# When GpSimd may issue its embedding gathers: an opening held back and paced by TensorE's cycles, with two due times for a field of four gathers

## The chip, the cores and the metric

One NeuronCore of a Trainium2 chip runs the whole kernel as one program. The metric is device time in microseconds (us) per execution. The engines run in parallel, each from its own queue in order: TensorE (PE; its weight loads are PEld), VectorE (DVE), ScalarE (ACT), GpSimd (POOL) and SyncE (SP, which here only issues transfers). They wait for each other by semaphores.

## The reference, cut to what matters

For each of 2048 samples, 40 table rows of 32 floats are looked up; every pair of fields gives one bilinear value, and a three-layer tower turns the 780 values and 16 dense ones into one number.

```
e = stack([tbl_f[ids[:, f]] for f in range(40)], axis=1)        # (2048, 40, 32)
z = einsum('bpd,pde,bpe->bp', e[:, iidx], bilinear, e[:, jidx]) # 780 pairs
h = relu(concat([z, dense_ctx]) @ W_top1 + b_top1)              # 512
h = relu(h @ W_top2 + b_top2)                                   # 256
y = h @ W_top3                                                  # (2048, 1)
```

## The kernel before, in words

The samples are cut into five blocks of 256, 512, 512, 512 and 256 (`ROWS`). The fields are cut into ten chunks of four, taken from the last chunk to the first (`CHUNK_OF_STEP`). A block's 50 pairs of chunks (units) are worked off in **cycles** of TensorE: one unit of 512 samples per cycle, or up to two units of 256. Block 0 has cycles 0 to 24, then come three times 50 cycles, and block 4 has cycles 175 to 199 (`FIRST_CYCLE`).

In cycle `g` TensorE does, in this order: `project(g + 1)` (bilinear matrices times the rows of one chunk, into PSUM, L833 and L842), `sum_up(g - 1)` (L858: the products that VectorE made, summed over the 32 dimensions; its last matmul raises the semaphore `summed`, so `summed` reaches k at the end of the L858 matmuls of cycle k), pieces of other work (`look`, L779, and `mlp`, L888, of an earlier block), and the **turns** of that cycle. VectorE multiplies each projection by the other chunk's rows (L730, L712, L714, L718).

Fields reach SBUF in two ways. Fourteen fields with small tables can be looked up by one-hot matmuls (`look`; VectorE makes the one-hots, L694). All others are **gathered**: GpSimd issues one indirect transfer for each field and each tile of 128 samples (L498, 128 rows of 128 bytes, 16 KB). There are 430 of them, issued in one fixed order (`TURNS`, and within a turn its fields and tiles). A turn (L802 for four fields, L806 for fewer) waits until all gathers of its chunk have landed, transposes them into PSUM, and ScalarE copies them to where `project` reads them. In block 0 a turn is done two cycles before the first cycle of its chunk, later three (and that cycle's `project` runs one cycle early). Slots for gathered rows are seven turns deep (`R_SLOTS`), so the gathers may run well ahead.

What sets how far ahead is a table of **due** values: before a field's gathers GpSimd waits for `summed` to reach `DUE`. In the kernel before, `due` spreads the fields of a block evenly over its cycles, 0.8 block ahead (`LEAD`). The first 56 gathers have a due value of 0, that is no wait.

The transfers of SP that matter here: the bilinear matrices (`load_W`), the small tables (`load_tab`) and the indices broadcast for the one-hots (`load_wide`). They run on the same 16 DMA engines as the gathers.

Of the kernel before, what the change touches and what calls it, by code (L numbers as in the profile page):

```python
# [12 lines left out]
P = 128  # L13
# [8 lines left out]
ROWS = [256, 512, 512, 512, 256]  # L22
OFF = [sum(ROWS[:o]) for o in range(len(ROWS))]
BLOCKS = len(ROWS)
# [49 lines left out]
CYCLES, FIRST_CYCLE = [], []  # L74
# [135 lines left out]
JOB = {job: n for n, job in enumerate(JOBS)}  # L210
# [7 lines left out]
TURN_AT = {g: [] for g in range(-2, G)}  # L218
# [22 lines left out]
    TWIN_AT[min(_mix, max(turn_cycle(_o, _a + 1), TWIN_CYCLE[_n - 1] + 1 if _n else -2))].append(_n)  # L241


LEAD = 0.8
GATHER_ORDER = [[(c, f) for oo, c in TURNS if oo == o for f in GATHERED[(o, c)]] for o in range(BLOCKS)]


def due(o, c, f):
    at = o + GATHER_ORDER[o].index((c, f)) / len(GATHER_ORDER[o]) - LEAD
    b = int(at)  # L250
    return int(FIRST_CYCLE[b] + (at - b) * (FIRST_CYCLE[b + 1] - FIRST_CYCLE[b])) if at > 0 else 0


DUE = {(o, c, f): due(o, c, f) for o in range(BLOCKS) for c, f in GATHER_ORDER[o]}
assert all(at + 6 <= g or at == 0 for (o, c, f), at in DUE.items() for g in TURN_AT if (o, c) in TURN_AT[g])


U_SLOTS = 3
# [20 lines left out]
def dlrm_tower(nc, dense_ctx, ids, tables, W_top1, b_top1, W_top2, b_top2, W_top3, bil, out):  # L279
    with ExitStack() as ctx:  # L280
# [6 lines left out]
        def sem(name):  # L287
            return ctx.enter_context(nc.semaphore(name))
# [64 lines left out]
        U_made, multiplied, summed = sem("U_made"), sem("multiplied"), sem("summed")  # L353
        z_kept, z_read = sem("z_kept"), sem("z_read")
        mlp_full, misc_kept = sem("mlp_full"), sem("misc_kept")
# [124 lines left out]
        @block.gpsimd  # L480
        def _(pool):
            nc.gpsimd.memset(ident[:], 0.0).then_inc(ident_made, 1)
            nc.gpsimd.iota(row_of_i[:], pattern=[[1, KC]], base=0, channel_multiplier=KC).then_inc(row_of_made, 1)
            pool.wait_ge(ident_made, 1)
            nc.gpsimd.affine_select(out=ident[:], in_=ident[:], compare_op=ALU.not_equal, fill=1.0, base=0,
                                    pattern=[[-1, P]], channel_multiplier=1).then_inc(ident_made, 1)
            pool.wait_ge(ids_loaded, 16)
            for n, (o, c) in enumerate(TURNS):
                if n >= R_SLOTS:
                    pool.wait_ge(turned, n - R_SLOTS + 1)  # L490
                for f in GATHERED[(o, c)]:
                    field = CF * CHUNK_OF_STEP[c] + f
                    if DUE[(o, c, f)]:
                        pool.wait_ge(summed, DUE[(o, c, f)])
                    if n == FIRST_TURN[1] and f == GATHERED[(o, c)][0]:
                        pool.wait_ge(ids_rest_loaded, 16)
                    for t in range(ROWS[o] // P):
                        nc.gpsimd.indirect_dma_start(  # L498
                            out=rows[:, n % R_SLOTS, t, f, :], out_offset=None, in_=tables[field][:, :],
                            in_offset=bass.IndirectOffsetOnAxis(  # L500
                                ap=idx[:, OFF[o] // P + t, field:field + 1], axis=0),
                        ).then_inc(gathered[n % R_SLOTS], 16)

        @block.scalar
        def _(act):
# [26 lines left out]
            def keep_turn(o, c):  # L532
                n, N = TURN[(o, c)], ROWS[o]
                at = 2 * (U_USE[("turn", o, c)] % U_SLOTS)
                J = CHUNK_OF_STEP[c]
                if free_of(o, J):
                    act.wait_ge(multiplied, free_of(o, J))
                act.wait_ge(turned, n + 1)
                for _, lo, hi in pieces([CF * J + f for f in GATHERED[(o, c)]]):
                    last = nc.scalar.activation(x_of(o, J)[lo * DIM:hi * DIM, :], U[lo * DIM:hi * DIM, at, 0:N],  # L540
                                                ACT.Copy)
                last.then_inc(turn_kept, 1)
# [422 lines left out]
```

## Time and profile before

| | |
|---|---|
| median of 3 runs | 762.37 us (761.96 to 764.04) |
| the profiled execution | 762.65 us, of which its span is 760.9 us |
| TensorE | busy 730.4 us, 96% of the span |
| GpSimd | busy 428.6 us, 430 gathers, the last one starts at 660.4 us |
| VectorE | busy 582.9 us, 77% |
| granted TensorE clock | 0.982 over the span |

The times of instructions count from the span's start. A gather's time on POOL is the time to issue it; its landing shows only where TensorE waits for it. "Turn 0" is the first turn that TensorE does, and so on; gathers are counted from 1 in the order of issue.

### The profile page before, as it was taken

Reading aid. Unit: us, or ns where it says so; the run is one execution under the profiler, and the core shown is the slowest. Engines: PE = TensorE matmul, PEld = TensorE weight load, DVE = VectorE, ACT = ScalarE, POOL = GpSimd, SP = SyncE. Lnnn points to the kernel's source line nnn. Section 1 sums busy time; section 2 is a strip of 40 time slices with the busy share of each in tenths; the row PEclk is TensorE's granted clock in tenths of the full one; section 3 lists DMA queues with packets and bytes.
Section 4 is the critical chain, followed back from the end, with each engine's and each line's share of the span. In section 5 each row is a group of like instructions: output and inputs, shape, how many; then the busy total and the mean of one; then the engine's idle time right before and its main releaser. Section 6 shows DMA issues by size and latency. Waiting matters only on the chain.

```text
span 760.9 us, 18595 instructions
## 1 busy us (share of the span) xinstructions
PE 730.4 (96%) x8058; PEld 291.5 (38%) x8058; DVE 582.9 (77%) x701; ACT 199.2 (26%) x362; POOL 428.6 (56%) x437
## 2 busy tenths in 40 slices
PE   4589899999999999999999999999999999999998
PEld 3245555433333333333232334323233344454445
DVE  5468988788898997687697888688698897575650
ACT  5233232521303132323113132331213113221211
POOL 7777777777777777777777775553232333300000
PEclk9699999999999999999999999999999999999999
DMA  4567440201012111202002110200001000000000
GB/s 97 105 110 103 88 95 14 43 14 35 14 16 38 22 26 16 41 14 34 15 14 42 14 33 12 27 10 17 7 6 21 6 17 8 9 2 1 3 2 2
DMA packets 62572, 22.69 MB, mean 30 GB/s; under 512 B 45283, under 2 KB 61677, under 8 KB 62490
## 3 DMA queue, kind: packets, MB, share of 16 engines
q1 hardware_dynamic: 48702, 14.37, 8.7%
q0 software_dynamic: 13760, 7.07, 8.0%
q8 instruction: 63, 1.03, 0.6%
q14 instruction: 19, 0.16, 0.1%
q10 hardware_dynamic: 28, 0.06, 0.0%
HBM read 21.40 MB, written 0.07 MB: 28 GB/s over the span
## 4 chain that ended last, share of the span: by engine, by line
PE 91%; POOL 3%; DVE 3%; issue 2%; DMA 1%; ACT 0%; DVEq 0%
PE U L833 29%; PE bank_z L858 26%; PE misc L888 15%; PE misc L779 12%; PE U L842 4%; POOL rows L498 3%; PE U L806 2%; PE U L888 2%; DVE prod L730 2%; PE U L802 1%; DMA rows<-in_tbl,idx 1%; DVE ones L694 1%; PE bank_z L866 0%; DMA idx<-in_ids 0%; ACT x_T L540 0%
## 5 line engine op out<-in xcount | busy, mean ns | idle before, releaser
L498 POOL DMA_INDIRECT rows<-in_tbl,idx x430 | 427.8, 995 | 232.1 <-issue 117.6
L730 DVE TENSOR_TENSOR prod<-U,x_T 128x1024 f32<-128x1024 f32 (+1 forms) x314 | 342.6, 1128 | 67.3 <-PE U L833 63.2
L858 PE MATMUL bank_z<-prod,select 128*32 128x512 f32 (+1 forms) x2000 | 216.8, 523 | 0.0
L833 PE MATMUL U<-x_T,W 32*128 32x512 f32 (+1 forms) x1440 | 193.0, 552 | 9.6 <-ACT x_T L540 5.4
L694 DVE TENSOR_SCALAR ones<-idx_wide,row_of 125x2048 bf16<-125x2048 f16 (+3 forms) x180 | 107.4, 627 | 28.8 <-PE misc L779 19.4
L779 PE MATMUL misc<-ones,tabs 125*32 125x512 bf16 (+1 forms) x1890 | 121.4, 357 | 0.0
L730 DVE TENSOR_TENSOR prod<-U,x_look 128x1024 f32<-128x1024 f32 (+1 forms) x90 | 88.1, 1004 | 39.6 <-PE U L833 38.2
L833 PEld LDWEIGHTS U<-x_T,W 32*128 32x128 f32 x1440 | 75.4, 187 | 98.1 <-DVE prod L730 49.9
L888 PE MATMUL misc<-z,W 128*32 128x512 f32 (+1 forms) x952 | 100.4, 530 | 0.0
L858 PEld LDWEIGHTS bank_z<-prod,select 128*32 128x32 f32 x2000 | 45.5, 109 | 141.8 <-issue 94.7
L779 PEld LDWEIGHTS misc<-ones,tabs 125*32 125x32 bf16 x1890 | 64.6, 101 | 74.0 <-issue 40.8
L540 ACT ACTIVATE x_T<-U 32x512 f32<-32x512 f32 (+5 forms) x52 | 26.7, 514 | 181.4 <-PE U L802 122.9
L529 ACT ACTIVATE z<-bank_z 128x512 f32<-128x512 f32 (+1 forms) x35 | 17.9, 512 | 152.5 <-PE bank_z L858 139.9
L833 PE MATMUL U<-x_look,W 32*128 32x512 f32 (+1 forms) x360 | 52.6, 548 | 0.2 <-DVE prod L730 0.2
L888 PEld LDWEIGHTS misc<-z,W 128*32 128x32 f32 x952 | 30.8, 110 | 54.4 <-issue 47.6
L567 ACT ACTIVATE x_twin<-x_T 32x512 f32<-32x512 f32 (+1 forms) x80 | 43.4, 542 | 2.7 <-DVE prod L718 1.6
L888 PE MATMUL misc<-h,W 128*32 128x512 f32 (+3 forms) x272 | 34.4, 539 | 0.0
L842 PE MATMUL U<-x_twin,W 32*64 32x512 f32 (+1 forms) x200 | 33.1, 535 | 0.0
L549 ACT ACTIVATE x_look<-misc 128x512 f32<-128x512 f32 (+5 forms) x15 | 7.6, 506 | 80.2 <-PE misc L779 80.1
L833 PEld LDWEIGHTS U<-x_look,W 32*128 32x128 f32 x360 | 20.4, 185 | 20.2 <-DVE prod L730 10.0
L584 ACT ACTIVATE h<-misc,b 128x512 f32<-128x512 f32 (+1 forms) x17 | 10.6, 624 | 64.9 <-PE misc L888 64.9
L842 PE MATMUL U<-x_T,W 32*64 32x512 f32 (+1 forms) x160 | 27.2, 531 | 0.0
(71 smaller groups left out, 288.7 us busy)
## 6 DMA issues: line engine op xcount, KB each, us to landing
rows<-in_tbl,idx POOLq DMA_INDIRECT x430
idx_wide<-idx_rows SPq DMA_DIRECT2D x6, 500.0 KB
idx_wide<-idx_rows SPq DMA_DIRECT2D x6, 375.0 KB
idx_wide<-idx_rows SPq DMA_DIRECT2D x3, 187.5 KB
W<-in_W_top SPq DMA_DIRECT2D x35, 2.0 KB
W<-_L_rec_bilinear_matrices SPq DMA_DIRECT2D x4, 128.0 KB
W<-in_W_top SPq DMA_DIRECT2D x1, 512.0 KB
idx_wide<-idx_rows SPq DMA_DIRECT2D x2, 250.0 KB
```

Source lines behind the costliest of these rows:

```text
L498: nc.gpsimd.indirect_dma_start(out=rows[:, n % R_SLOTS, t, f, :], out_offset=None, in_=tables[field][:, :], in_offset=bass.IndirectOffsetO ...
L529: nc.scalar.activation(z[:, at % Z_SLOTS, 0:ROWS[o]], bank_z[:, 0:ROWS[o]], ACT.Copy).then_inc(z_kept, 1)
L540: last = nc.scalar.activation(x_of(o, J)[lo * DIM:hi * DIM, :], U[lo * DIM:hi * DIM, at, 0:N], ACT.Copy)
L567: nc.scalar.activation(x_twin[r * DIM:(r + 1) * DIM, 1, 0:N], x_of(o, a + 1)[(CF - 1 - r) * DIM:(CF - r) * DIM, :], ACT.Copy)
L694: nc.vector.tensor_scalar(ones[:, n % ONES, 0:len(fs), 0:N], idx_wide[job % 2][:, 0:len(fs), 0:N], row_of[0:KP, k:k + 1], None, ALU.is_equ ...
L730: last = nc.vector.tensor_tensor(to[:, :, m * N:(m + n) * N].rearrange("p r (m n) -> p r m n", m=n), U[:, at:at + 2, m * N:(m + n) * N].re ...
L779: last = nc.tensor.matmul(misc[f * DIM:(f + 1) * DIM, 0:N], tabs[0:KP, LOOKED.index(field), part, k * DIM:(k + 1) * DIM], ones[:, n % ONES ...
L806: last = nc.tensor.matmul(U[f * DIM:(f + 1) * DIM, at, t * P:(t + 1) * P], rows[:, n % R_SLOTS, t, f, :], ident[:], start=True, stop=True, ...
L833: last = nc.tensor.matmul(U[:, at + r % 2, m * N:(m + 1) * N], W[row, at_W:at_W + P], x_of(o, a)[row, :], start=True, stop=True, skip_grou ...
L842: last = nc.tensor.matmul(U[side * P // 2:(side + 1) * P // 2, at + r % 2, m * N:(m + 1) * N], W[row, at_W + side * P // 2:at_W + (side + ...
L858: last = nc.tensor.matmul(bank_z[r * DIM:(r + 1) * DIM, 0:N], sel, prod[:, (2 * g + r // 2) % P_SLOTS, r % 2, m * N:(m + 1) * N], start=(k ...
L888: last = nc.tensor.matmul(res, lhs, rhs, start=(t == 0), stop=(t == depth - 1), skip_group_check=True)
```

## The change: two waits and another table of due values

The table `DUE` gets an entry for every two tiles (`STEP`) of a field rather than one for each field, so in a block of 512 samples a field's four gathers are two pairs, each with its own wait; in a block of 256 a field is one pair. The values come from `due_times`: the first 24 gathers (`FREE`) are due at 0, the next eight at 1, those from the 33rd on (`HELD`) at a pace of 3.3 gathers in a cycle from cycle 2 in block 0 (`OPENING`) and later at the rate at which a block uses them up; and none later than `SOON` = 4 cycles ahead of the turn, or 2 cycles in block 0, at the earliest 1. And the second turn's gathers wait until the first look-up is in SBUF (`misc_kept`).

```diff
-LEAD = 0.8
...
-def due(o, c, f):
-    at = o + GATHER_ORDER[o].index((c, f)) / len(GATHER_ORDER[o]) - LEAD
-    b = int(at)
-    return int(FIRST_CYCLE[b] + (at - b) * (FIRST_CYCLE[b + 1] - FIRST_CYCLE[b])) if at > 0 else 0
-
-
-DUE = {(o, c, f): due(o, c, f) for o in range(BLOCKS) for c, f in GATHER_ORDER[o]}
...
+FREE, HELD, OPENING, SOON, STEP = 24, 32, 3.3, 4, 2
...
+def due_times():
+    due, n, at = {}, 0, 2.0
+    for o in range(BLOCKS):
+        steady = ROWS[o] // P * len(GATHER_ORDER[o]) / (FIRST_CYCLE[o + 1] - FIRST_CYCLE[o])
+        for c, f in GATHER_ORDER[o]:
+            turned_at = next(g for g in TURN_AT if (o, c) in TURN_AT[g])
+            for t in range(0, ROWS[o] // P, STEP):
+                wanted = int(at) if n >= HELD else 1 if n >= FREE else 0
+                due[(o, c, f, t)] = min(wanted, turned_at - SOON if o else max(turned_at - 2, 1))
+                n += min(STEP, ROWS[o] // P)
+                if n > HELD:
+                    at += min(STEP, ROWS[o] // P) / (OPENING if at < FIRST_CYCLE[1] else steady)
+    return due
+
+
+DUE = due_times()
...
+                if n == 1:
+
+                    pool.wait_ge(misc_kept, JOB[("look", 0, 0)] + 1)
                 for f in GATHERED[(o, c)]:
                     field = CF * CHUNK_OF_STEP[c] + f
-                    if DUE[(o, c, f)]:
-                        pool.wait_ge(summed, DUE[(o, c, f)])
...
                     for t in range(ROWS[o] // P):
+                        if DUE.get((o, c, f, t)):
+                            pool.wait_ge(summed, DUE[(o, c, f, t)])
                         nc.gpsimd.indirect_dma_start(
```

The due values that follow from both tables, for the turns that the prediction speaks of:

| turn | stands in cycle | its gathers | due before | due after |
|---|---|---|---|---|
| 0 | -2 | 1 to 8 | 0 | 0 |
| 1 | -1 | 9 to 16 | 0 | 0, and the look-up's wait |
| 2 | 0 | 17 to 24 | 0 | 0 |
| 3 | 2 | 25 to 32 | 0 | 1 |
| 4 | 4 | 33 to 40 | 0 | 2 |
| 5 | 7 | 41 to 48 | 0 | 4 and 5 (from the 43rd) |
| 6 | 10 | 49 to 56 | 0 | 6, 7, 8 (from the 53rd) |
| 7 | 14 | 57 to 64 | 1 to 3 | 9 to 11 |
| 9 (block 1) | 22 | 67 to 82 | 4 to 7 | 12 to 16 |
| 13 | 34 | 107 to 122 | 14 to 17 | 24 to 30 |
| 14 | 40 | 123 to 138 | 18 to 21 | 31 to 36 |
| 15 | 46 | 139 to 150 | 22 to 24 | 39 to 42 |
| 18 (block 2) | 72 | 171 to 186 | 35 to 40 | 54 to 61 |

## Rows read from the trace of the kernel before

**Rows 1.** The page: busy time by engine in 40 equal slices of the span.

```profile
PE   4589899999999999999999999999999999999998
...
POOL 7777777777777777777777775553232333300000
```

**Rows 2.** Waits of TensorE over the span: who for whom, us in total, times, longest.

```profile
PE U L802 <- DMA rows<-in_tbl,idx: 6.7, 2, 4.1
PE U L833 <- ACT x_T L540: 5.4, 6, 3.0
```

**Rows 3.** Timeline of POOL, the gathers: start, duration, idle before and its end.

```profile
14.34 0.94 POOL L498 DMA_INDIRECT rows<-in_tbl,idx  x1 [0.30 <-issue]
...
23.12 0.94 POOL L498 DMA_INDIRECT rows<-in_tbl,idx  x1 [0.30 <-issue]
...
33.60 0.94 POOL L498 DMA_INDIRECT rows<-in_tbl,idx  x1 [0.30 <-issue]
34.85 0.95 POOL L498 DMA_INDIRECT rows<-in_tbl,idx  x1 [0.30 <-issue]
...
44.05 0.94 POOL L498 DMA_INDIRECT rows<-in_tbl,idx  x1 [0.30 <-issue]
...
54.86 0.94 POOL L498 DMA_INDIRECT rows<-in_tbl,idx  x1 [0.30 <-issue]
...
71.65 0.94 POOL L498 DMA_INDIRECT rows<-in_tbl,idx  x1 [0.30 <-issue]
...
162.20 1.03 POOL L498 DMA_INDIRECT rows<-in_tbl,idx  x1 [0.30 <-issue]
...
183.37 0.94 POOL L498 DMA_INDIRECT rows<-in_tbl,idx  x1 [0.30 <-issue]
...
198.34 0.95 POOL L498 DMA_INDIRECT rows<-in_tbl,idx  x1 [0.30 <-issue]
```

**Rows 4.** Timeline of TensorE: the turns (L802, L806) and four sums (L858).

```profile
29.29 0.66 PE L802 MATMUL U<-ident,rows 128*128 128x128 f32 x2 [4.09 <-DMA rows<-in_tbl,idx]
...
39.69 0.41 PE L802 MATMUL U<-ident,rows 128*128 128x128 f32 x2 [2.56 <-DMA rows<-in_tbl,idx]
...
42.61 1.57 PE L858 MATMUL bank_z<-prod,select 128*32 128x256 f32 x16
...
51.05 0.44 PE L802 MATMUL U<-ident,rows 128*128 128x128 f32 x2
...
60.74 0.44 PE L802 MATMUL U<-ident,rows 128*128 128x128 f32 x2
...
64.15 1.94 PE L858 MATMUL bank_z<-prod,select 128*32 128x256 f32 x16
...
75.70 0.44 PE L802 MATMUL U<-ident,rows 128*128 128x128 f32 x2
...
79.96 1.07 PE L858 MATMUL bank_z<-prod,select 128*32 128x256 f32 x16
...
119.93 1.93 PE L858 MATMUL bank_z<-prod,select 128*32 128x256 f32 x16
...
169.95 0.66 PE L802 MATMUL U<-ident,rows 128*128 128x128 f32 x4
...
189.67 0.66 PE L802 MATMUL U<-ident,rows 128*128 128x128 f32 x4
...
207.36 1.06 PE L806 MATMUL U<-ident,rows 128*32 128x128 f32 x24
```

**Rows 5.** Timeline of ACT: the first look-up's copy, which raises `misc_kept` to 1.

```profile
18.40 0.38 ACT L549 ACTIVATE x_look<-misc 128x256 f32<-128x256 f32 x1 [2.79 <-PE misc L779]
```

**Rows 6.** The chain of work that ended last, up to 80 us: start and length.

```profile
33.60 5.95 DMA rows<-in_tbl,idx
```

**Rows 7.** DMA issues of SP by size: count, KB each, median us to landing.

```profile
W<-_L_rec_bilinear_matrices SPq DMA_DIRECT2D x30, 4.0 KB, 2.2
```

**Rows 8.** Stretch 118 to 122 us: busy PE, PEld, DVE, ACT, POOL, then PEclk, DMA share, GB/s.

```profile
118.00:122.00 4.00, 4.00 (x36) 1.64 (x36) 3.24 (x6) 0.00 (x0) 3.09 (x4) 0.60 0.09 16
```

More of the change, by code:

```diff
@@ L241 @@
     TWIN_AT[min(_mix, max(turn_cycle(_o, _a + 1), TWIN_CYCLE[_n - 1] + 1 if _n else -2))].append(_n)
-LEAD = 0.8
+FREE, HELD, OPENING, SOON, STEP = 24, 32, 3.3, 4, 2
 GATHER_ORDER = [[(c, f) for oo, c in TURNS if oo == o for f in GATHERED[(o, c)]] for o in range(BLOCKS)]
-def due(o, c, f):
-    at = o + GATHER_ORDER[o].index((c, f)) / len(GATHER_ORDER[o]) - LEAD
-    b = int(at)
-    return int(FIRST_CYCLE[b] + (at - b) * (FIRST_CYCLE[b + 1] - FIRST_CYCLE[b])) if at > 0 else 0
-DUE = {(o, c, f): due(o, c, f) for o in range(BLOCKS) for c, f in GATHER_ORDER[o]}
-assert all(at + 6 <= g or at == 0 for (o, c, f), at in DUE.items() for g in TURN_AT if (o, c) in TURN_AT[g])
+def due_times():
[12 more added lines that the diff above has]
+DUE = due_times()
 U_SLOTS = 3
```

## The prediction, made before the changed kernel was run

> **What bounds the kernel now.** I read the page first, then the waits of TensorE, then the timelines of POOL and of TensorE side by side, and last the chain of waits in the opening. The page shows two engines near their limit, in different parts of the span [rows 1]. TensorE is busy nine tenths or more from the sixth to the 39th slice: nothing can be won in there, and whatever makes it wait is added to the end. GpSimd stands at seven tenths for twenty slices, some 380 us. That is not idling: a gather takes 0.94 us and the next follows 0.30 us later, so with gathers alone, back to back, POOL shows no more. For half of the kernel GpSimd is as full as it can be, and a pause there is made good only if there is slack behind it.
>
> TensorE waits for gathered rows 6.7 us in all, in two waits [rows 2]. These are turns 1 and 2, at 29.29 and 39.69 us, after idle times of 4.09 and 2.56 us [rows 4]. The chain of waits goes from turn 2 back over 5.95 us of landing to the 24th gather at 33.60 us [rows 6], and from there gather by gather to the start of the span. So the opening is set by the rate at which POOL issues.
>
> How much slack POOL has later comes from setting each turn against its last gather [rows 3, 4]: turn 3 starts 7.0 us after its last gather was issued (51.05 less 44.05), turn 4 5.9 us (60.74 less 54.86), turn 13 7.75 us (169.95 less 162.20), turn 14 6.3 us (189.67 less 183.37), turn 15 9.0 us (207.36 less 198.34). Landing has to fit into that. So 190 us into the span the gathers are still only just in time.
>
> **Prices that the sum needs.** *Spacing.* Neighbours stand 1.25 us apart (34.85 less 33.60); over a long stretch, from the 53rd (71.65) to the 138th gather (183.37), it is 111.7 us for 85 steps, 1.31 us each [rows 3]. *Landing* of a gather of 16 KB, counted from its start: at most 5.95 us [rows 6]; for the short end the nearest row is a load of 4 KB by SP, 2.2 us [rows 7]. For the 16th and the 24th gather, which run among the large opening loads, I take the middle, 4.0 us; later 3.0 us, nearer to the short end, since turns 4 and 14 found their rows in time at 5.9 and 6.3 us.
>
> The Trainium skill's page DMA: Bandwidth & Descriptors, section Anatomy of one DMA — SWDGE (gpsimd) path, gives about 2.0 us fixed per transfer and the bytes at 436 GB/s, by which I estimate 2.04 us for a gather. The 5.95 us of the chain is nearly three times that, so the measured row decides for the opening; with 2.04 us all through, the sum below would come out at about 774 us.
>
> **The change part by part.**
>
> *The hold at turn 1.* The ninth gather, now at 14.34, waits for the first look-up's copy, which ends at 18.40 + 0.38 = 18.78 [rows 5]; with a hand-over of 0.1 us that is 4.5 us later. Nothing pulls this copy forward: it waits for TensorE's look-up matmuls. Behind the held instruction stand all later gathers. The 24th moves from 33.60 to 38.1 and lands at 42.1. TensorE's own way to turn 2 is shorter: the 16th lands at 23.12 + 4.5 + 4.0 = 31.6, 2.3 to 2.4 us after 29.29, and turn 2 had 2.56 us of idle time ahead of it, so TensorE would be there at 39.5. Turn 2 goes to 42.2: **2.5 us late** (bounds 0.7 and 4.4, by landing).
>
> *The hold at the 25th gather (due 1).* `summed` reaches 1 at the end of the first sum, 42.61 + 1.57 = 44.18, which is 4.5 us behind turn 2 [rows 4]. With turn 2 at 42.2 that is 46.7, and the 25th gather starts at 46.8 and not at 34.85: 12 us later. The rest of turns 3 and 4 follows without a further wait, since `summed` is 2 long before the 33rd. The 32nd starts 9.2 us after the 25th, the 40th 20.0 us after it (44.05 and 54.86 less 34.85), so at 56.0 and 66.8, and they land at 59.0 and 69.8. Turn 3, now at 51.05, is 8.1 us late; from there TensorE's own way to turn 4 is 9.7 us, to 68.8, and the rows come at 69.8. Turn 4 stands at 69.9 and not 60.74: **9.1 us late** (bounds 6.5 and 13.9, with landing at 2.2 or 5.95 us throughout).
>
> *The pace in cycles 4 to 11.* The 43rd to 48th gathers wait for `summed` 5, the sum that ends at 64.15 + 1.94 = 66.09, or 5.35 us behind turn 4. Five steps of 1.25 us and 3.0 us of landing put the last rows 14.6 us behind turn 4; TensorE needs 15.0 us to get there (75.70 less 60.74). No loss, up to 2.6 us at a landing of 5.95. The 53rd waits for `summed` 8, which comes at 79.96 + 1.07 + 9.1 = 90.1; it starts at 90.2 and not at 71.65, so POOL is now **18.6 us late** while TensorE is 9.1 us late. From here on POOL is back to back again: up to the 138th gather the due values (9 to 36) are passed before POOL comes to them.
>
> *What is late next.* The 18.6 us meet the thin slack of turns 13 and 14. The 122nd gather goes from 162.20 to 180.8 and lands at 183.8; TensorE would be at turn 13 at 169.95 + 9.1 = 179.1. The 138th goes from 183.37 to 202.0 and lands at 205.0, against 189.67 now: turn 14 is **15.3 us late**. In short, the end is late by POOL's delay, 18.6, less the 6.3 us of slack, plus 3.0 us of landing. Turn 15 then finds its rows: 198.34 + 18.6 + 3.0 = 219.9, against 207.36 + 15.3 = 222.7.
>
> *After that.* The due values keep the last gathers of a turn four cycles ahead (`SOON`). Four cycles are some 12 us (from turn 14 to 15, 17.7 us for six [rows 4]); the most that wait for one such value are six gathers, 5 x 1.31 + 3.0 = 9.6 us. So I put the later blocks at nothing. If a cycle there were 20% shorter, it would cost up to 1 us for each turn.
>
> *The second due time in a field* and the waits themselves: about twice as many waits in GpSimd's queue. The first 56 gathers have none before, later ones have, and both show 0.30 us between neighbours [rows 3], so a wait that is met costs nothing that can be seen. Splitting a field can win nothing where rows are never early enough.
>
> *The clock.* From 118 to 122 us the granted clock is 0.60 [rows 8], partly at 1.2 rather than 2.4 GHz, and the sum inside it takes 1.93 us where the one at 79.96 takes 1.07 [rows 4]. A stall of TensorE can bring such a stretch, 0.9 us or somewhat more. Those after turns 3 and 13 lie under the next wait for rows; I count none and leave it to the range.
>
> *Sum.* 762.65 us for the profiled execution, plus 15.3: 777.95; the median stands 0.28 us below it, so 777.7 us.
>
> **Rivals.**
>
> *A: POOL makes up its delay.* If the steps above 1.25 us come from transfers that the change keeps apart, 85 steps lose 0.06 us each, 5.5 us. Turn 14 is then 9.8 us late, hardly more than turn 4 at 9.1: 772 us. With short landing also, the bound of the opening is left, 6.5 us: 769. For it: most gathers take 0.94 us. Against it: the DMA engines are nearly empty behind 118 us (share 0.09 [rows 8]) and the long steps go on.
>
> *B: faster.* The held gathers leave the DMA engines to the loads of the opening, and turns 1 and 2 lose their waits of 6.65 us; 756 us. The Trainium skill, DMA: Bandwidth & Descriptors, section Queues, rings and completion order, says that a DMA engine alternates between its queues packet by packet, which would let held gathers speed up the loads of SP; no row here separates it. It decides for faster only if turn 3 isn't late, that is if its last gather starts by 51.05 - 2.2 = 48.8, its first by 39.6, and so the first sum ends 4.6 us before 44.18. But the 24th gather can't land before 38.1 + 2.2 = 40.3.
>
> *C: no change.* The delay of turns 3 and 4 is given back: VectorE does its work on tables during the stall, and cycles 3 to 7, some 5 us each (51.05 to 75.70), run faster afterwards. Full recovery would leave 762. Against it: VectorE's queue is in order, its products wait for projections of rows that haven't come, and POOL's pace hangs on the same cycles.
>
> *D: heavier.* Landing near 6 us all through makes turn 4 13.9 us late, turn 5 16.5, POOL 26.0 and turn 14 25.7: 788 us.
>
> **How the numbers follow.** The forecast has 0.58, with its own range of 774 to 785 (landing between 2.2 and some 5 us); A 0.25 (768 to 774), B 0.06, C 0.05, D 0.06. The forecast and A together hold 0.83, so the range is 768 to 785. A measurement of this kernel can tell about 0.3%, 2.3 us. Faster 0.06 (B), within 0.3% 0.05 (C), slower 0.89.
>
> **What would show it.** Right: POOL idle from about 13.5 to 18.8 us and from about 39 to 46, TensorE waiting for rows at turns 3 and 4, the 53rd gather near 90 us, and waits for rows again at turns 13 and 14, near 184 and 205 us, none after. Wrong: turn 3 without a wait of 5 us or more; a step of the later gathers near 1.25 us with no wait at turns 13 and 14 (then A); waits for rows in blocks 2 to 4 (then `SOON` is too short, and the time lies above).

## The result and the profile after

The changed kernel takes 780.72 us (median of 10 runs, 780.08 to 784.37) where the kernel before takes 762.17 us (10 runs, 759.15 to 765.27). The ratio is 1.025, 95% interval 1.023 to 1.027: slower by 18.6 us. The forecast was 777.7 us with a range of 768 to 785, and slower. The profiled execution of the changed kernel takes 783.36 us with a span of 781.6 us, 20.7 us above that of before; it lies 2.6 us above its own median, so the trace shows some 2 us more than the runs do.

Three lines of the page, the span in 40 slices (they answer to [rows 1]; PEclk is the granted clock in tenths):

```profile
PE   4466899997999999999999999999999999999998
POOL 5735577777767666655557565655567565400000
PEclk9677899999999999999999999999999999999999
```

TensorE's dip in the opening is deeper and the tenth slice, around 190 us, has a new dent of 7. GpSimd shows gaps in the first slices and then runs at seven tenths up to some 200 us: it goes back to back there, as it did before the change. Its fives and sixes behind that are the new pace in the later blocks; TensorE has no wait for rows there.

TensorE's waits for gathered rows, against 6.7 us in two waits in [rows 2]:

```profile
PE U L815 <- DMA rows<-in_tbl,idx: 25.6, 6, 6.9
```

The timeline of POOL (answers to [rows 3]; start, duration, and the idle time before with what ended it): the 9th, 24th, 25th, 32nd, 40th, 41st, 53rd, 122nd and 138th gather.

```profile
18.93 0.94 POOL L511 DMA_INDIRECT rows<-in_tbl,idx  x1 [4.84 <-ACT x_look L562]
...
38.45 0.94 POOL L511 DMA_INDIRECT rows<-in_tbl,idx  x1 [0.30 <-issue]
49.34 0.95 POOL L511 DMA_INDIRECT rows<-in_tbl,idx  x1 [9.94 <-PE bank_z L871]
...
59.02 1.02 POOL L511 DMA_INDIRECT rows<-in_tbl,idx  x1 [0.30 <-issue]
...
69.08 0.94 POOL L511 DMA_INDIRECT rows<-in_tbl,idx  x1 [0.30 <-issue]
74.15 0.94 POOL L511 DMA_INDIRECT rows<-in_tbl,idx  x1 [4.12 <-PE bank_z L871]
...
97.65 0.95 POOL L511 DMA_INDIRECT rows<-in_tbl,idx  x1 [4.50 <-PE bank_z L871]
...
187.65 1.22 POOL L511 DMA_INDIRECT rows<-in_tbl,idx  x1 [0.30 <-issue]
...
208.46 0.94 POOL L511 DMA_INDIRECT rows<-in_tbl,idx  x1 [0.30 <-issue]
```

The pauses stand where the diff put them: 4.84 us ahead of turn 1's gathers, 9.94 us ahead of the 25th, and more where the pace binds (4.12 us at the 41st and 4.50 at the 53rd, and, not shown here, 3.18 at the 43rd and 1.23 at the 51st). Between the 53rd and the 138th there is none. The 53rd is 26.0 us later than in [rows 3]. From there to the 138th it is 110.8 us for 85 steps, 1.30 us each; before it was 1.31. GpSimd did not get faster.

The timeline of TensorE (answers to [rows 4]): turns 1 and 2, the first sum, turns 3, 4 and 5, the sum of cycle 8 that lets the 53rd gather go, turns 6, 13 and 14.

```profile
31.33 0.66 PE L815 MATMUL U<-ident,rows 128*128 128x128 f32 x2 [6.15 <-DMA rows<-in_tbl,idx]
...
43.93 0.66 PE L815 MATMUL U<-ident,rows 128*128 128x128 f32 x2 [6.33 <-DMA rows<-in_tbl,idx]
...
47.10 1.94 PE L871 MATMUL bank_z<-prod,select 128*32 128x256 f32 x16
...
63.55 0.66 PE L815 MATMUL U<-ident,rows 128*128 128x128 f32 x2 [6.95 <-DMA rows<-in_tbl,idx]
...
74.76 0.44 PE L815 MATMUL U<-ident,rows 128*128 128x128 f32 x2
...
93.04 0.41 PE L815 MATMUL U<-ident,rows 128*128 128x128 f32 x2 [1.73 <-DMA rows<-in_tbl,idx]
...
95.42 1.94 PE L871 MATMUL bank_z<-prod,select 128*32 128x256 f32 x16
...
105.72 0.44 PE L815 MATMUL U<-ident,rows 128*128 128x128 f32 x2
...
190.34 1.09 PE L815 MATMUL U<-ident,rows 128*128 128x128 f32 x4 [4.23 <-DMA rows<-in_tbl,idx]
...
211.10 0.63 PE L815 MATMUL U<-ident,rows 128*128 128x128 f32 x4 [0.67 <-DVE prod L743]
```

Turn 6 of the kernel before, from the same view of its trace:

```profile
89.50 0.44 PE L802 MATMUL U<-ident,rows 128*128 128x128 f32 x2
```

Against the kernel before, turn 2 is 4.2 us late, turn 3 12.5, turn 4 14.0, turn 5 17.3, turn 6 16.2, turn 13 20.4 and turn 14 21.4. Behind turn 14 nothing is added: the span is 20.7 us longer. The waits of TensorE behind turn 13 are for VectorE, not for rows.

How long a gather takes to land, from the chain of work that ended last in the changed kernel (start, length), and beside it the same stretches with the granted clock as the third number from the right and the DMA share as the second (the view can show a share above 1):

```profile
38.45 5.34 DMA rows<-in_tbl,idx
...
59.02 4.39 DMA rows<-in_tbl,idx
...
86.24 6.66 DMA rows<-in_tbl,idx
...
187.65 2.56 DMA rows<-in_tbl,idx
```

```profile
38.40:43.90 5.50, 0.00 (x0) 0.00 (x0) 3.24 (x6) 0.00 (x0) 0.94 (x1) 0.64 0.73 129
59.00:63.50 4.50, 0.00 (x0) 0.00 (x0) 0.35 (x1) 0.00 (x0) 3.56 (x4) 0.66 1.47 151
86.20:93.00 6.80, 5.11 (x67) 2.31 (x59) 6.80 (x11) 0.75 (x2) 4.61 (x5) 0.89 0.62 116
187.60:190.30 2.70, 0.00 (x0) 0.00 (x0) 0.46 (x1) 0.00 (x0) 2.16 (x2) 0.97 0.07 12
```

Where the DMA engines are nearly idle (0.07) a gather lands 2.56 us after its start; in the three stretches with a share of 0.6 and more it takes 4.4 to 6.7 us. The two don't go in step: 4.39 us stands beside 1.47, and 6.66 us beside 0.62. The granted clock is 0.64 and 0.66 in the first two of these stalls.

### The profile page after: what moved, and what is told of

Read it like the earlier page. It is cut to its first block, busy times and chain, and to the rows that moved or that the text cites. A ratio compares the mean times of both kernels' runs of the same rounds, so it can differ in the third digit from the quotient of the medians.

```text
span 781.6 us, 18595 instructions
## 1 busy us (share of the span) xinstructions
PE 731.5 (94%) x8058; PEld 290.6 (37%) x8058; DVE 581.9 (74%) x701; ACT 199.2 (25%) x362; POOL 426.9 (55%) x437
## 4 chain that ended last, share of the span: by engine, by line
PE 84%; POOL 6%; issue 3%; DMA 3%; DVE 2%; ACT 2%; DVEq 0%; POOLq 0%
PE U L846 26%; PE bank_z L871 24%; PE misc L901 14%; PE misc L792 11%; POOL rows L511 6%; PE U L855 3%; DMA rows<-in_tbl,idx 2%; PE U L901 2%; PE U L815 2%; PE U L819 2%; DVE prod L743 1%; DVE ones L707 0%; ACT W L614 0%; PE bank_z L879 0%; ACT x_T L553 0%
## 5 line engine op out<-in xcount | busy, mean ns | idle before, releaser
L846 PE MATMUL U<-x_T,W 32*128 32x512 f32 (+1 forms) x1440 | 189.9, 560 | 9.7 <-ACT x_T L553 5.7
L792 PE MATMUL misc<-ones,tabs 125*32 125x512 bf16 (+1 forms) x1890 | 123.0, 360 | 0.0
L846 PEld LDWEIGHTS U<-x_T,W 32*128 32x128 f32 x1440 | 73.1, 189 | 95.8 <-DVE prod L743 50.5
L815 PE MATMUL U<-ident,rows 128*128 128x128 f32 x72 | 14.1, 309 | 26.3 <-DMA rows<-in_tbl,idx 25.6
L846 PEld LDWEIGHTS U<-x_look,W 32*128 32x128 f32 x360 | 20.8, 185 | 20.6 <-issue 10.9
```

What stands on the lines that cost most here:

```text
L792: last = nc.tensor.matmul(misc[f * DIM:(f + 1) * DIM, 0:N], tabs[0:KP, LOOKED.index(field), part, k * DIM:(k + 1) * DIM], ones[:, n % ONES ...
L815: last = nc.tensor.transpose(U[:, at, t * P:(t + 1) * P], rows[:, n % R_SLOTS, t].rearrange("p f d -> p (f d)"), ident[:])
L846: last = nc.tensor.matmul(U[:, at + r % 2, m * N:(m + 1) * N], W[row, at_W:at_W + P], x_of(o, a)[row, :], start=True, stop=True, skip_grou ...
```

## The experiments

The theory to be tested (Q): GpSimd's queue is short of time for the first 200 us, a pause in it travels, and what the pause costs is decided where the slack behind it is thinnest. The rivals: L, the hold helps SP's loads and pays for itself; O, only the opening counts and the pace from the 41st gather on doesn't; S, more waits and later due times cost by themselves.

**One hold taken away: `no_hold`.**

```diff
-                if n == 1:
-                    pool.wait_ge(misc_kept, JOB[("look", 0, 0)] + 1)
```

> The changed kernel without the wait at turn 1; the due values stay. Theory Q (a pause in GpSimd's queue travels through all later gathers, and the end is late by the larger of two: the delay of turns 3 to 5, or GpSimd's delay at the 138th gather less the slack of turn 14): the 24th gather starts at 33.6 us as before, the first sum ends at 44.2, the 25th gather starts near 44.5 instead of 49.3, and everything behind it is some 4.8 us earlier than in the changed kernel: 776 us (775 to 777.5). Theory L (the hold keeps the DMA engines free for SP's loads and so pays for itself): no gain, 780 us or more.

Measured: 774.61 us, ratio to before 1.0159 (1.0123 to 1.0196), 6 us below the changed kernel; 0.4 us under the range of Q. The 25th gather, from POOL's timeline of this run, against 49.34 us:

```profile
44.45 0.94 POOL L508 DMA_INDIRECT rows<-in_tbl,idx  x1 [10.00 <-PE bank_z L868]
```

It starts where Q put it, and the same pause of 10 us stands ahead of it. L falls: without the hold the kernel is faster. The gain beyond the 4.8 us that Q expected is made at turn 3. Two landings from the chain of this run, at turns 3 and 13, and from the timelines the 53rd gather, turn 6 and turn 13:

```profile
53.94 2.52 DMA rows<-in_tbl,idx
...
179.55 2.50 DMA rows<-in_tbl,idx
```

```profile
89.43 0.95 POOL L508 DMA_INDIRECT rows<-in_tbl,idx  x1 [3.41 <-PE bank_z L868]
```

```profile
97.47 0.44 PE L812 MATMUL U<-ident,rows 128*128 128x128 f32 x2
...
182.18 1.09 PE L812 MATMUL U<-ident,rows 128*128 128x128 f32 x4 [4.18 <-DMA rows<-in_tbl,idx]
```

Turn 3's last gather lands in 2.52 us, with a DMA share of 0.15 beside it, where the changed kernel needed 4.39 us, and turn 3 comes 7.0 us earlier than there. Turn 13 still waits 4.18 us for its rows.

**The other hold and the opening's pace taken away: `free56`.**

```diff
-FREE, HELD, OPENING, SOON, STEP = 24, 32, 3.3, 4, 2
+FREE, HELD, OPENING, SOON, STEP = 56, 56, 3.3, 4, 2
```

> The changed kernel with the first 56 gathers free of due values as before (FREE and HELD at 56); the wait at turn 1 and the two due times for a field stay. Theory Q: only the pause of 4.7 us at turn 1 is left. Turn 2 is 4.2 us late, turn 3 not more; the 138th gather is 4.7 us late and lands before TensorE, itself 4.2 us late, comes to turn 14, so no wait there: 766.5 us (765.5 to 768). Theory L: turn 2 is late, but the loads of SP come earlier and give some of it back: 764 us or less.

Measured: 767.73 us, ratio 1.0061 (1.0041 to 1.0081). The hold at turn 1 alone costs some 4.7 us (0.61% of 762 us). TensorE's waits for rows in this run:

```profile
PE U L815 <- DMA rows<-in_tbl,idx: 12.3, 2, 6.6
```

Two waits as before, at turns 1 and 2, together 5.6 us longer; none behind them, as Q said. One detail of Q is missed: turn 3 is 5.7 us late and turn 2 only 4.4, although TensorE doesn't wait for rows between them. The granted clock from 44.0 to 56.8 us, between these two turns, is 0.72, against 0.85 between them in the kernel before.

**Both holds, and no pace: `fast_pace`.**

```diff
-FREE, HELD, OPENING, SOON, STEP = 24, 32, 3.3, 4, 2
+FREE, HELD, OPENING, SOON, STEP = 24, 32, 8.0, 4, 2
```

> The changed kernel with OPENING at 8.0 rather than 3.3 gathers in a cycle; both holds stay as they are, so that turns 1 to 4 are as late as in the changed kernel (turn 4 at 14.0 us late), but from the 41st gather on GpSimd goes on back to back. Theory Q: the 53rd gather is some 14.5 us late instead of 26.0; turn 5 needs no wait for rows; the 138th gather starts near 198 and lands before TensorE is at turn 14 (204): no waits at turns 13 and 14, 776.5 us (775 to 778). Theory O (the cost is made in the opening alone, what the pace does from the 41st gather on is of no account): 780.7 us, no change.

Measured: 775.16 us, ratio 1.0161 (1.0124 to 1.0198). Turns 4, 13 and 14 in TensorE's timeline:

```profile
73.87 0.44 PE L815 MATMUL U<-ident,rows 128*128 128x128 f32 x2
...
184.69 0.66 PE L815 MATMUL U<-ident,rows 128*128 128x128 f32 x4
...
204.42 0.66 PE L815 MATMUL U<-ident,rows 128*128 128x128 f32 x4
```

Turn 4 is as late as in the changed kernel (13.1 us against 14.0), and turns 13 and 14 have no wait, 14.7 us late instead of 20.4 and 21.4 (by the spans 12.3 us are left of it at the end). With 8.0 the later due values fall as well, that of the 138th gather from 36 to 15. O falls: the pace behind the two holds costs 0.9% (1.025 less 1.0161, with some 0.4% of uncertainty), 6.8 us by the ratios and 5.6 by the medians.

**The pace and the two due times alone: `paced_only`.** Without the wait at turn 1, and

```diff
-FREE, HELD, OPENING, SOON, STEP = 24, 32, 3.3, 4, 2
+FREE, HELD, OPENING, SOON, STEP = 40, 40, 3.3, 4, 2
```

> The changed kernel without the wait at turn 1 and with the first 40 gathers free (FREE and HELD at 40); the pace of 3.3 gathers in a cycle and the two due times for a field stay. Theory Q: the due values of the 41st to 56th gather (2 to 6) are met when GpSimd comes to them (the 53rd needs summed 5, which is there at 66.1, and starts at 71.65), so nothing is late: 762.2 us, within 0.3%. Theory S (more waits in GpSimd's queue, or gathers due later in blocks 1 to 4, cost by themselves): slower by 2 us or more, with waits for rows behind 200 us.

Measured: 761.31 us, ratio 0.9991 (0.9967 to 1.0015): no difference. S falls, for the number of waits and for due times as late as these. The pace does bind in this run, at the 59th and the 61st gather:

```profile
81.95 0.94 POOL L508 DMA_INDIRECT rows<-in_tbl,idx  x1 [2.23 <-PE bank_z L868]
...
86.66 1.05 POOL L508 DMA_INDIRECT rows<-in_tbl,idx  x1 [2.52 <-PE bank_z L868]
```

The two pauses fit into the slack. But the run doesn't show that the changed kernel's pace would be free without the holds, because its due values aren't the same: the rate is, but with `HELD` at 40 the count starts eight gathers later, and from the 41st gather on they are two to four cycles lower (the 53rd is due at 5 and not at 8). With the changed kernel's values GpSimd's lag behind TensorE hardly depends on the holds. The 53rd gather is 26.0 us late where turn 6 is 16.2 us late, a lag of 9.8 us; in `no_hold` it is 17.8 where turn 6 is 8.0, again 9.8. At turn 13 the wait is 4.23 us in the one and 4.18 in the other. An estimate for no holds at all, from [rows 3] and [rows 4]: the 53rd gather would wait for 79.96 + 1.07 = 81.03, 9.4 us more than 71.65, and turn 13 would be 9.4 - 7.75 + 2.56 = 4.2 us late. No run tried these values without a hold.

**The hold of the 25th gather alone: `only_25th`.** Without the wait at turn 1, and `OPENING` at 8.0.

> The changed kernel with the hold of the 25th to 32nd gather alone: no wait at turn 1, and OPENING at 8.0 so that from the 41st gather on GpSimd goes back to back. Theory Q: the 25th gather starts near 44.5 (9.6 us late), turn 4 comes some 8 to 9 us late (GpSimd issues the 40th near 64.4 and TensorE's way from turn 3 is no shorter), and the 138th gather, 9.6 us late at 193, lands by 196, before TensorE gets to turn 14 near 198: no wait for rows behind turn 4, and 769.5 to 771.5 us. Theory A (the parts add up: 18.5 us less 5.0 for turn 1 and less 5.5 for the pace): 770 us; if the parts shield each other, the time lies 2 us or more away from 770.

Measured: 769.22 us, ratio 1.0099 (1.0079 to 1.0119), 0.3 us under Q's range. The 25th gather starts at 45.89 us and not near 44.5, behind a 24th that took 6.66 us to land. The last wait for rows in the chain is at turn 3, none behind turn 4. By the ratios the two holds cost 0.61% and 0.99% alone and 1.61% (1.24 to 1.98) together: within these limits they add up. The pace adds 0.9% on top of both holds and 0.6% on top of this one (`no_hold` less `only_25th`), which the runs can't tell apart. What it costs alone wasn't run, since `paced_only` has lower due values.

**What makes a gather land late: `late_wide`.** In the changed kernel, the 500 KB index broadcast that SP issues at 86 us comes 24 small loads later.

```diff
-            load_wide(1, 2)
-            for t, row, at, m in W1_LOADS[len(W1_LOADS) // 2:]:
+            for n, (t, row, at, m) in enumerate(W1_LOADS[len(W1_LOADS) // 2:]):
+                if n == 24:
+                    load_wide(1, 2)
```

> The changed kernel with the broadcast of the indices of the third look-up job of block 1 (500 KB, issued at about 86 us) issued 24 small loads, some 9 us, later. In the changed kernel the 48th gather takes 6.66 us to land from 86.24 on, where at turn 13 a gather takes 2.56. Theory W (a gather lands late while one of SP's big loads is under way): the 48th gather lands in 3 us or less, turn 5 loses its wait for rows of 1.7 us, and the time falls by 1 to 2 us to 779 to 780, unless the next gathers meet the load instead. Theory D (landing depends on the gathers' own number or on the clock): landing stays near 6.7 us and the time at 780.7.

Measured: 780.84 us, ratio 1.0252 (1.0219 to 1.0286). Turn 5 in this run:

```profile
90.77 0.44 PE L816 MATMUL U<-ident,rows 128*128 128x128 f32 x2
```

The 48th gather starts at 85.77 us and turn 5 finds its rows at 90.77 without a wait, so they landed within 5.0 us, not 6.66. The wait that stood behind the broadcast is gone; a landing within 3 us, as W put it, isn't shown. The time is not shorter by an amount that the runs can tell. Turn 13 has a longer wait instead, 5.42 us and not 4.23:

```profile
187.96 1.08 PE L816 MATMUL U<-ident,rows 128*128 128x128 f32 x4 [5.42 <-DMA rows<-in_tbl,idx]
```

GpSimd still sets it: its 53rd gather, at 95.45 us, is 23.8 us late where turn 6 is 14.0, once more a lag of 9.8 us.

**Loads moved away from the 24th gather: `tabs_later` and `tabs_wide_later`.** Both change the kernel before.

```diff
-            for q in (3, 2):
-                for f in GROUPS[q]:
-                    load_tab(sp, q, f)
+            for f in GROUPS[3]:
+                load_tab(sp, 3, f)
...
             for c in range(5, CHUNKS):
                 load_W(c)
+                if c == 5:
+                    for f in GROUPS[2]:
+                        load_tab(sp, 2, f)
```

> The kernel before the change, with the four small tables of the third look-up group (about 600 KB) loaded after the matrices of the sixth chunk instead of ahead of them, so that they are not under way when the 24th gather lands. Theory W: its landing of 5.95 us becomes 3 to 4 us, turn 2 comes up to 2.5 us earlier and all behind it: 759.5 to 761 us. Theory D: landing as before, 762.2 us.

Measured: 763.31 us, ratio 1.0008 (0.999 to 1.0025). Turns 2 and 3:

```profile
38.91 0.41 PE L804 MATMUL U<-ident,rows 128*128 128x128 f32 x2 [2.68 <-DMA rows<-in_tbl,idx]
...
50.96 0.41 PE L804 MATMUL U<-ident,rows 128*128 128x128 f32 x2 [0.67 <-DMA rows<-in_tbl,idx]
```

A miss for W: turn 2 still waits 2.68 us (2.56 in [rows 4]), and the time isn't shorter. The loads behind the tables move up in SP's queue, and a new wait of 0.67 us stands at turn 3.

For the second, `load_wide(0, 1)` moves from ahead of `load_W(3)` to behind it as well.

> As the run before, and the smaller index broadcast (187 KB) for the second look-up job is issued after the matrices of the fourth chunk instead of ahead of them. Theory W: also the 16th gather, which took 6.1 us, lands sooner, by up to 1 us; as turn 2 hangs on the 24th gather, little more comes of it: 759 to 761 us. Theory D: 762.2 us, or later if the broadcast then comes too late for its look-up.

Measured: 761.61 us, ratio 1.0002 (0.9983 to 1.0021). Again no gain. The chain of this run goes over a landing of 5.66 us from 34.04 on, as before, and that of `tabs_later` over one of 6.50 us at turn 3. That another load stands in the way each time is an argument; no view here names the load.

**SP's queue held instead: `sp_holds`.** In the kernel before, SP waits for turn 2 behind the matrices of the fourth chunk:

```diff
             load_W(3)
+            sp.wait_ge(turned, 3)
             load_W(4)
...
             for c in range(5, CHUNKS):
+                if c == CHUNKS - 1:
+                    load_wide(1, 3)
                 load_W(c)
-            load_wide(1, 3)
```

> The kernel before the change with the hold on the other queue: SP waits for turn 2 ahead of the matrices of the fifth chunk, so that these, the small tables and the later matrices aren't under way while the 17th to 24th gather land; the third block-1 broadcast goes ahead of the last matrices. Theory W (a gather lands late while SP's loads fill the DMA engines): the 24th gather, started at 33.6, lands in 2.5 to 3.5 us instead of 5.95, turn 2 comes at about 37.2 instead of 39.7; but SP's loads then meet the gathers of turns 3 and 4, so of the 2.5 us something between none and all is left: 759.5 to 762. Theory D (landing depends on the gathers' own number or on the clock): landing stays near 6 us, and the time is that of before or longer.

Measured: 767.73 us, ratio 1.0075 (1.0055 to 1.0096). Turns 2 and 3, and VectorE's wait for index broadcasts:

```profile
36.34 0.41 PE L804 MATMUL U<-ident,rows 128*128 128x128 f32 x2 [0.50 <-DMA rows<-in_tbl,idx]
...
50.54 0.66 PE L804 MATMUL U<-ident,rows 128*128 128x128 f32 x2 [4.21 <-DMA rows<-in_tbl,idx]
```

```profile
DVE ones L696 <- DMA idx_wide<-idx_rows: 13.7, 2, 8.2
```

The second of these waits, what TensorE did behind it, and the stretch that follows (the granted clock is the third number from the right):

```profile
101.64 0.81 DVE L696 TENSOR_SCALAR ones<-idx_wide,row_of 125x2048 bf16<-125x2048 f16 x1 [5.50 <-DMA idx_wide<-idx_rows]
...
103.62 2.08 PE L835 MATMUL U<-x_T,W 32*128 32x256 f32 x8 [3.16 <-DVE prod L732]
```

```profile
104.00:117.00 13.00, 13.00 (x90) 4.91 (x88) 7.59 (x11) 0.00 (x0) 9.98 (x10) 0.50 0.46 113
```

Here W is plain in the landing: the 24th gather starts at 33.94 and is landed at 36.34, 2.4 us, with the DMA share at 0.10; turn 2 is 3.4 us earlier than in [rows 4]. But the loads meet the gathers of turn 3 (32nd gather from 44.93 on: 5.48 us, wait 4.21), and a broadcast behind them in SP's queue comes late for the one-hots. Of the 13.7 us of waits, 8.22 stood there before the change as well (8.49); the 5.50 us at 101.64 are new. TensorE then waits 3.16 us, and the clock granted from 104 to 117 us is 0.50, where the kernel before has 1.00 from 105 to 116. Turn 7 is 12.2 us late behind it, turn 6 was 2.0. The profiled execution, 771.25 us, is the longest of the six, so this stretch may be shorter in the others. The time, put at 759.5 to 762 us, is missed: by the ratio all is lost again and 5.7 us more (0.75%). No version here beats the kernel before.

## Why the prediction was right, and where its sizes were off

The direction and the mechanism held, and so did the places in the main: a wait at turn 5 was not forecast, and those forecast at turns 4 and 14 did not come. The size was 3 us short on the median (777.7 against 780.7), within the range. By the profiled executions it said 15.3 us late and the trace shows 20.7. The term that was too small is the landing of a gather in the opening, put at 4.0 us for turn 2 and 3.0 behind it and measured at 5.34 (turn 2), 4.39 (turn 3) and 6.66 (turn 5).

*GpSimd as the second full engine, and slack of 6 to 9 us at turns 13 to 15:* right, but for a misread row: [rows 1] shows GpSimd at seven tenths for 24 slices, some 460 us, and not for twenty, which changes nothing in the sum. `fast_pace` and the changed kernel show it from both sides: with GpSimd 14 us late and TensorE as late, no wait at turns 13 and 14; with GpSimd 26 us late, a wait of 4.23 us there.

*The hold at turn 1:* the 24th gather was put at 38.1 and starts at 38.45. Mis-sized was the landing, 5.34 us and not 4.0: turn 2 is 4.2 us late and not 2.5, near the upper bound of 4.4. Alone the hold costs 4.7 us (`free56`).

*The hold of the 25th:* 46.8 predicted, 49.34 measured. 1.7 us of it come from turn 2. Some 0.6 us come from a step that I took over unchanged: from turn 2 to the end of the first sum it is 5.1 us (43.93 to 47.10 + 1.94) and not 4.5. Its matmuls take 1.94 us against 1.57 in [rows 4]. The clock granted from 46.0 to 49.1 us is 0.50, behind a stall of 6.33 us; before, it was 0.62 from 39.7 to 44.2, behind one of 2.56.

*Turns 3 and 4:* 8.1 and 9.1 us predicted, 12.5 and 14.0 measured. The landing at turn 3 was 4.39 us and not 3.0. The row-bound step that I let decide at turn 4 did not: TensorE has no wait for rows there. Its own way from turn 3 took 11.2 us and not 9.7. The clock granted from 63.5 to 74.8 us is 0.68, behind a stall of 6.95 us, and 1.00 from 51.0 to 60.8 before; the first sum in it takes 1.94 us and the next 1.07. I had left this to the range.

*The pace in cycles 4 to 11:* "no loss" at turn 5 was wrong by the landing again: 6.66 us, a wait of 1.73, where 3.0 were assumed; the bound at 5.95 had given 2.6 us of loss. Nearly as much again comes from a wait of 1.54 us for VectorE's products at 82.47 us, which the sum had no term for; `free56` and `fast_pace`, with no wait for rows at turn 5, have it too (1.61 and 1.44 us). From turn 5 to the end of cycle 8's sum it is 4.3 us and not 5.3, which gives 1.0 us back. The 53rd gather stood 26.0 us late against 18.6.

*What is late next:* the rule "GpSimd's delay, less slack, plus landing" holds. The 122nd gather was 25.45 us late: 25.45 - 7.75 + 2.56 = 20.3 at turn 13, measured 20.4. In `no_hold` it gives 17.35 - 7.75 + 2.50 = 12.1, measured 12.2. I had put the last wait at turn 14. It was turn 13 alone; after that wait TensorE took 20.8 us and not 19.7 to turn 14, 1.0 us more, and found its rows there, though only just (by the same landing they came near 208.46 + 2.56 = 211.0, and turn 14 starts at 211.1).

*Later blocks, the second due time, the number of waits:* put at nothing, and nothing was seen: no wait of TensorE for rows behind turn 13 in the changed kernel, and `paced_only`, with the second due time and about as many waits, within 0.3%.

*Rival A* (GpSimd makes up its delay): the step stayed at 1.30 us. *Rival B* (faster): VectorE's wait for the first index broadcast is 7.4 us in the changed kernel and 8.5 before, but it is 7.4 us in `tabs_later`, too, which holds no gather; that the loads gained by the hold isn't shown, and turns 1 and 2 waited longer, not less. The rule of the Trainium skill that it leaned on, that a DMA engine alternates between its queues (DMA: Bandwidth & Descriptors, section Queues, rings and completion order), fits the late landing of gathers beside loads in `sp_holds`, though no run separates the packets, and none shows loads that a gather slows. The estimate of 2.04 us from the fit on that page comes near what nearly idle engines show, 2.56 and 2.4 us, and is short by a factor of two to three in the stretches with a DMA share of 0.6 and more. *Rival C* (no change): nothing of the delay was given back; turn 5 was later than turn 4. *Rival D* (heavier) had turn 4 (13.9 us late, measured 14.0) and the 53rd gather's 26.0 us, from landings near 6 us all through. That is partly luck: they were 4.4 to 6.7 us in the opening, with the slower clock and the wait for VectorE on top, and 2.56 us at turn 13, so the end came sooner than it said.

The 2.6 us between the profiled execution and the median go with the mean granted clock, but loosely: it is 0.967 in the profiled one, 0.967 to 0.969 in the others from 781.9 us up, and 0.969 to 0.974 in those of 780.1 to 780.8 us. What makes the clock differ between them stays open; no run was made for it.

## What to carry to other kernels

An engine that looks seven tenths busy can be full: look at the gap between neighbours, and then find the one place behind it where a consumer comes closest to its supply, since a pause costs its length less that slack, wherever it is made. A due time that is counted in the consumer's cycles fixes, where it binds, how far the producer lags behind the consumer, however late both are (9.8 us in three traces here), so it is the due value that has to leave room for the thinnest slack: two to four cycles lower, the pauses that the pace made fitted in. And when two versions are compared for their pace, compare their due values, not only the rate. Last, the price of a transfer taken from a quiet stretch doesn't hold for a loaded one: take it from the stretch in which the moved transfer will run.

## What the runs showed of the hardware that I had not expected

The landing of a 16 KB gather varied from 2.6 to 6.7 us within the changed kernel, and over all runs with the DMA share of its stretch, though not in step with it: in the chains 2.2 to 3.3 us at 0.06 to 0.24 (both ends in `late_wide`), 4.2 to 6.7 us at 0.49 and more (4.24 in `fast_pace`, 6.66 in the changed kernel). Moving the loads by a little (`tabs_later`, `tabs_wide_later`) left a late landing at turn 2 or put one at turn 3; only holding SP's queue took it away at turn 2, and then it stood at turn 3.

The spread between executions of one program goes with the granted clock. Of `paced_only`, the profiled execution, the longest of ten, took 769.07 us at a mean clock of 0.971, the shortest 759.5 us at 0.984. In the profiled one the stretch from 70 to 84 us ran nearly all at 1.2 GHz:

```profile
70.00:84.00 14.00, 13.55 (x111) 6.33 (x108) 8.99 (x15) 0.99 (x3) 9.33 (x10) 0.52 0.33 73
```

In the kernel before the same stretch was granted in full. Turn 5 is 7.2 us late in that trace, without a wait for rows. What the granted clock does around the stalls of the opening differs from execution to execution; no run tried why.
